# Moving the first weight splits from two attention turns to two cross attention turns, and reordering two expert starts

**Profile.** The page is one execution under the profiler, slowest core; times in us unless marked ns, Lnnn a source line. Parts: engine busy times, 40 slices in busy tenths (PEclk is TensorE's granted clock), DMA queues, the critical chain, the costliest instruction groups (busy, mean ns, idle before and its releaser), DMA issues.

```text
span 755.7 us, 15692 instructions
## 1 busy us (share of the span) xinstructions
PE 683.4 (90%) x5692; PEld 554.8 (73%) x5692; DVE 537.6 (71%) x1097; ACT 314.9 (42%) x595; POOL 84.3 (11%) x126
## 2 busy tenths in 40 slices
PE   6998899998899889995888679999999999999994
PEld 4766778876677667884454557888888888888884
DVE  2687666676788676777488667677777777777776
ACT  2433456653445353332555454333433343333331
POOL 0000101111334320001234210000000000000001
PEclk9998999999999999998899889999999999999999
DMA  8501000000000002411000001244333443344321
GB/s 287 203 2 43 2 2 2 2 2 1 2 3 2 1 1 82 128 44 42 1 2 1 22 21 30 63 123 121 98 97 110 117 113 97 97 126 117 97 76 56
DMA packets 19329, 46.01 MB, mean 61 GB/s; under 512 B 2949, under 2 KB 7173, under 8 KB 19278
## 3 DMA queue, kind: packets, MB, share of 16 engines
q1 hardware_dynamic: 19278, 45.31, 20.3%
HBM read 43.96 MB, written 1.35 MB: 60 GB/s over the span
## 4 chain that ended last, share of the span: by engine, by line
PE 54%; DVE 10%; ACT 2%; issue 2%; POOL 0%; DVEq 0%; ACTq 0%
PE T L1480 18%; PE S L1480 17%; PE OB L1480 10%; PE M L1480 8%; DVE fm L1019 1%; DVE X L1326 1%; DVE OU L1144 1%; DVE bst L1333 1%; DVE fms L1012 1%; PE T L1627 1%; DVE OT L1162 0%; DVE O L1156 0%; ACT X L884 0%; PE S L1983 0%; DVE rec L1154 0%
## 5 line engine op out<-in xcount | busy, mean ns | idle before, releaser
L751 ACT ACTIVATE hidh<-PT 128x512 fp32r<-128x512 f32 x82 | 52.0, 635 | 115.8 <-DVE PT L1303 115.8
L1480 PE MATMUL S<-blkl,hidh 128*128 128x256 f32 x328 | 93.4, 285 | 2.7 <-DVE hidl L1308 2.7
L1480 PE MATMUL S<-blkh,hidh 128*128 128x256 f32 x328 | 92.8, 283 | 0.0
L1480 PE MATMUL S<-blkh,hidl 128*128 128x256 f32 x328 | 92.8, 283 | 0.0
L757 ACT ACTIVATE SM<-T 128x512 f32<-128x512 f32 x82 | 49.0, 597 | 102.6 <-PE T L1480 102.6
L1480 PEld LDWEIGHTS S<-blkl,hidh 128*128 128x128 f32 x328 | 62.5, 191 | 7.0 <-ACT hidh L751 3.1
L1119 DVE TENSOR_REDUCE mxp<-S 128x8 f32<-128x1024 f32 x48 | 56.6, 1221 | 12.8 <-PE S L1480 12.8
L1480 PEld LDWEIGHTS S<-blkh,hidh 128*128 128x128 f32 x328 | 62.6, 191 | 3.8 <-issue 0.2
L1480 PE MATMUL T<-HTl,blkh 128*128 128x512 f32 x164 | 64.9, 396 | 0.0
L1480 PE MATMUL T<-HTh,blkl 128*128 128x512 f32 x164 | 64.9, 395 | 0.0
L1480 PE MATMUL T<-HTh,blkh 128*128 128x512 f32 x164 | 64.8, 395 | 0.0
(11 more groups left out here) (261 smaller groups left out, 1495.5 us busy)
## 6 DMA issues: line engine op xcount, KB each, us to landing
PR<-route_w SPq DMA_DIRECT2D x62, 256.0 KB, 3.8
blk<-in_blocks SPq DMA_DIRECT2D x41, 384.0 KB, 3.9
PR<-route_w SPq DMA_DIRECT2D x6, 512.0 KB, 4.0
CTXT<-in_ctxT SPq DMA_DIRECT2D x1, 1024.0 KB, 8.9
CTX<-in_ctx SPq DMA_DIRECT2D x1, 1024.0 KB, 11.8
out<-X SPq DMA_DIRECT2D x4, 256.0 KB, 2.2
X<-in_x SPq DMA_DIRECT2D x1, 768.0 KB, 7.0
w_qk<-in_w_qk SPq DMA_DIRECT2D x2, 256.0 KB, 3.9
```

What stands on the lines that cost most here:

```text
L751: act.activation(hidh[half][:, :], hidm[half][:, :], ACT.Copy).then_inc(s_hh, 1)
L1480: return pe.matmul(out_, lhsT, rhs, start=start, stop=stop, **kw)
```

**Timings so far.**

| what | value |
|---|---|
| time, median of 3 runs | 760.71 us |
| the profiled execution: its time, its span | 757.65 us, 755.7 us |
| TensorE matmul, VectorE, ScalarE busy (share of the span) | 683.4 us (90%), 537.6 us (71%), 314.9 us (42%) |
| granted TensorE clock, mean of the span | 0.975 |
| TensorE's and VectorE's share of the chain that ended last | 54%, 10% |
| split of one weight block: mask `blkm` (VectorE), low part `blkl` (VectorE), copy `blkh` (ScalarE), median of 41 | 555 ns, 952 ns, 830 ns |
| first mask (ATTN0, turn 5), second mask (turn 6) | at 56.05 us, at 67.80 us |
| transposed tokens of the second group: last copy ends; their logits start on TensorE; the logits reach SBUF | 454.67 us, 455.98 us, 458.30 us |

**Computes.**

```python
x = _layernorm(x + _L0_attn_ref(x, ...))           # ATTN0
x = _layernorm(x + _L0_xattn_ref(x, ctx_2048, ...))  # XATTN0
x = _layernorm(x + _L0_ffn_ref(x, ...))            # MLA0, ROUTE0, RULE0, MOE0
x = _layernorm(x + _L1_attn_ref(x, ...))           # ATTN1
x = _layernorm(x + _L1_xattn_ref(x, ctx_2048, mask))  # XATTN1
x = _layernorm(x + _L1_ffn_ref(x, ...))            # ROUTE1, RULE1, MOE1

def expert_ffn(x, wg, wu, wd):                       # layer 0
    h = jax.nn.silu(x @ wg) * (x @ wu) / SCALING
    return h @ wd
shared = expert_ffn(x, sh_gate, sh_up, sh_down)
for e in range(NR):
    combined = combined + w[..., e:e + 1] * expert_ffn(x, r_gate[e], r_up[e], r_down[e])
```

**Modification.** Three edits. (1) The split of blocks 0 and 1 of the first experts leaves the start of turns 5 and 6 (ATTN0). VectorE now issues it late in the turns in which sequences 3 and 4 of XATTN0 are `now`, between the layer norm of the sequence before and the features of the sequence after; ScalarE issues its copies one turn later each, after the copy of the values. (2) At the first experts' second block ScalarE issues Silu of unit 3 right after the high part of unit 2, ahead of the copy of the next block; TensorE issues unit 2's down product ahead of unit 3's broadcast. (3) At the second experts' start the second group's logits go ahead of both the up and the gate product of the shared block, where they stood between them.

```diff
@@ walk
-                    if name == "moe0" and ahead is not None and n in (5, 6):
-                        ahead(n - 5)
@@ ScalarE
-            def ahead(n):
+            def early_block(n):
                 splitter(MOES["moe0"])(n, n, 1)
...
                 def unit(half, u, slot, k):
-                    if not (isinstance(u, int) and u == 2):
+                    if not (isinstance(u, int) and u in (2, 3)):
                         silu(half, u)
                     hidden_high(half, u)
+                    if isinstance(u, int) and u == 2:
+                        silu(1, 3)
...
                 if now and now[0] is not MLA0:
                     values(*now)
+                if now in ((XATTN0, 4), (XATTN0, 5)):
+                    early_block(now[1] - 4)
                 if late_t(after):
                     x_t(*after)
@@ VectorE
-            def ahead(n):
+            def early_block(n):
                 split, low = splitter(MOES["moe0"])
                 split(n, n, 1)
                 low(n, n, 1)
...
                 if router(old) and not now:
                     logits(*router(old))
+                if now in ((XATTN0, 3), (XATTN0, 4)):
+                    early_block(now[1] - 3)
                 if after and after[0] is XATTN0:
                     reference_features(*after)
@@ TensorE
                     down(1, 1, 0)
+                    down(0, 2, 1)
                     broadcast(1, 3, first_expert)
-                    down(0, 2, 1)
                     gate_up(0, 4, 0, 2)
...
                 route(1)
+                group_logits(1)
                 gate_up = stages(MOES["moe1"])[0]
                 wait(pe, ROUTE1, "ht", 0, 1)
                 wait(pe, ROUTE1, "ht_h", 0, 1)
-                gate_up(0, MOES["moe1"]["u0"], 0, 0, which=(1,))
-                group_logits(1)
-                gate_up(0, MOES["moe1"]["u0"], 0, 0, which=(0,))
+                gate_up(0, MOES["moe1"]["u0"], 0, 0)
```

More of the change, by code:

```diff
@@ L448, in blocks, with walk @@
                 block(n, u0 + 2 * n, n % 2, n // 2 + 1, nxt)
-        def walk(turn, eng, start=None, rule=None, experts=None, last=None, early=None, readout=None, ahead=None):
+        def walk(turn, eng, start=None, rule=None, experts=None, last=None, early=None, readout=None):
             for name, chain in (("moe0", [ATTN0, XATTN0, MLA0]), ("moe1", [ATTN1])):
@@ L915, in readout @@
                 group_exp(1)
-            walk(turn, act, start, rule, experts, readout=readout, ahead=ahead)
+            walk(turn, act, start, rule, experts, readout=readout)
         @block.vector
@@ L1470, in readout @@
                 combine(RULE1, 1)
-            walk(turn, dve, start, rule, experts, last, early=early, readout=readout, ahead=ahead)
+            walk(turn, dve, start, rule, experts, last, early=early, readout=readout)
         @block.tensor
```

**After the run.** The edit saved 0.82% of the run time.

The changed kernel takes 751.41 us (median of 20 runs, 747.98 to 753.0) and the kernel before 756.75 us (median of 20 runs, 752.62 to 761.3). The ratio is 0.9918, with a 95% interval of 0.9899 to 0.9938 (it is not the quotient of the two medians, which is 0.9929). Times 756.75 that is 6.2 us saved, between 4.7 and 7.6. The profiled execution of the changed kernel has a span of 751.0 us (before 755.7 us).

The account below looks back on a forecast made before the run. The prediction took ATTN0's turns as a loop through TensorE, VectorE and ScalarE, XATTN0 and the experts' steady blocks as TensorE-bound. Savings of 6.8 - 0.3 + 1.4 + 0.8 = 8.7 us turn 760.7 into 752.0 us, range 747 to 757.

Parts of the forecast that it names:

- The moved splits are free in XATTN0: XATTN0: mask and low part (1.51 us) fit VectorE's idle 1.92 us; ScalarE's 0.83 us copy barely fits a 1.06 us gap.
- the charge of 0.3 us: XATTN0: 0.3 us subtracted from the forecast saving for the two turns that take the splits.
- The way to end slower: XATTN0: splits hold up its busier turns by 2.09 us each and the clock falls: 14 us lost, 766 us; slower 0.03.
- ATTN0's saving of 6.8 us: ATTN0: without the splits, three turns of about 8.41 us, saving 2.09 + 3.60 + 1.07 = 6.8 us.
- The first experts' second block, 1.4 us: First experts' second block: early Silu and down product in front remove TensorE's 1.48 us wait, saving 1.4 us.
- The second experts' start, 0.8 us gained: Second experts' start: logits begin at 454.67 instead of 455.98 us, moving up the tokens' low part; 0.8 us left.

**Why the prediction was right, and where its sum was off.**

**The main cause: the splits stood inside ATTN0's turns, which had no room for them.** In ATTN0 a turn goes round TensorE, VectorE and ScalarE in 8.4 us, with TensorE busy for 8.05 of them. With both splits moved to XATTN0 and nothing else changed, the kernel took 751.52 us against 756.97, a ratio of 0.9931 (0.9896 to 0.9965): 5.2 of the 6.2 us of the whole change, whose time is 751.41 us. The prediction put it down to a split on VectorE inside the loop. That is right, but the wait of the kernel before ran by way of ScalarE: its copy of the block waited 1.98 us for VectorE's mask and stood ahead of its copy of the values, and for the values TensorE waited 2.06 us, in the second such turn 2.11:

```profile
56.63 0.84 ACT L736 ACTIVATE blkh<-blkm 128x768 fp32r<-128x768 f32 x1 [1.98 <-DVE blkm L1231]
...
57.38 0.37 ACT L660 ACTIVATE VA<-M 128x256 f32<-128x256 f32 x1
...
58.00 0.41 PE L1503 MATMUL M<-CONST,X 128*128 128x128 f32 x2 [2.06 <-ACT VA L660]
```

VectorE's part holds the turn up as well. With only ScalarE's copies moved aside, the mask and low part, 1.51 us, stood ahead of the maxima, TensorE waited 1.50 us for these, and the two turns were still 1.45 and 1.49 us longer, 2.94 us together. With both parts in place the two turns cost 2.10 + 1.88 = 3.98 us at a clock of 1.00, in one execution. TensorE has no further wait for the maxima there, so the two hold-ups overlap and don't add up; what ScalarE's copy costs alone was not run. The rest is the clock that falls behind these waits.

**The moved splits are free in XATTN0: right, and the charge of 0.3 us was not needed.** The prediction read idle time of 1.92 us on VectorE and 1.06 us on ScalarE at the places where the parts go, and split times of 1.51 and 0.83 us. After, 0.47 and 0.33 us of idle time are left, still ended by TensorE, and the turns keep 9.77 us. The way to end slower, that the splits hold up XATTN0's turns instead and add 14 us, did not come about.

**ATTN0's saving of 6.8 us: right mechanism, a size that varies.** The sum was taken from one execution, in which the turns gave 6.73 us back, as forecast. In a second execution of the same ATTN0 code the three turns cost only 5.19 us more than without the splits. TensorE's two waits were the same, 2.06 and 2.11 us; the clock was at 0.82 in one turn, where the first execution had 0.83 and 0.86 in two. The part of the term that came from the clock, about 2.7 of 6.8 us, should have carried a range.

**The first experts' second block, 1.4 us: right, a little small.** The prediction was that Silu, which queued behind a copy, and the down product put in front would take away TensorE's wait of 1.48 us, and that the blocks behind it would keep the gain. From the router weights' transposes to the end of the first layer norm statistics behind these experts it took 64.16 us in all four traces with this edit, and 65.90 or 65.91 us in all four without: 1.75 us. Which of its two reorderings, Silu's or the down product's, brings it was not told apart.

**The second experts' start, 0.8 us gained: wrong, it loses about 1.15 us.** The step that failed is that the logits could begin 1.31 us earlier and so "moves up the low part of the tokens": it let the logits take no longer than the 1.9 us of the trace before. In that trace the up product stood ahead of the logits, and the clock rose during it. Put first, the logits ran at the lower level: 3.64 and 3.65 us in the two executions. They did begin earlier, 2.88 us behind the second group's transposes in place of 4.04, but the low part was ready later, 9.96 us behind them in place of 9.38. TensorE's wait of 1.61 us for it vanished from the trace only because TensorE was slower itself. The stretch from the second group's transposes to the second half's up product took 10.92 and 11.33 us with the logits first and 9.43 to 10.49 us in four executions with the logits between the products, 11.13 against 9.98 in the mean. In the total the loss is at the edge of the noise: this edit alone gave 757.86 us against 756.97, a ratio of 1.0033 (1.0000 to 1.0065). It is the clock and not the order: with matmuls of no use put into TensorE's waits ahead, the granted clock was 1.00, the logits took 1.97 us, and the order with the logits first was the shorter one, 7.87 against 8.26 us, with a wait for the low part of 0.19 against 1.58 us. Even so its gain is 0.4 us and not 0.8.

**The sum.** By the terms as measured in the traces it is 5.2 to 6.7, plus 1.75, minus 1.15: 5.8 to 7.3 us, against 6.2 by the ratio and 8.7 in the prediction. That the predicted time of 752.0 us lies within 0.6 us of the measured 751.41 is luck: it was counted from 760.71 us, the median of three runs, and the kernel before has a median of 756.75 us over 20, so a start 4.0 us too high made up for a saving 3.4 us too large by the medians. The gain by ratio, 0.8%, fell within the 1% to which the prediction gave 0.35; it held a gain of over 1% for likelier, at 0.62.

What stays open is how much of each kernel's spread over its runs comes from which stage's clock: only one execution of each kernel has a trace.

**What to carry to other kernels.**

Work put ahead of time belongs where its engine is already waiting for the one that bounds the stage; read that idle time, and what ends it, in the very turn, and not from the engine's share of the span. Follow a wait back through every engine that it passes: here TensorE waited for ScalarE, and ScalarE for VectorE, and taking away one of the two left most of the hold-up. Before pulling matmuls forward to the end of a stretch full of waits, look at the granted clock there: here whatever came first ran at the lower level, and the durations read from behind the rise didn't hold. A term that contains clock loss, read from one execution, is a range.

**What the runs showed of the hardware.**

The granted clock stayed at 0.50, which is 1.2 GHz, the lower of its two levels, through a stretch of the changed kernel in which TensorE was busy for 5.40 of 6.20 us (transposes, then the logits), behind a stage in which TensorE waited 0.33 to 1.29 us at a time:

```profile
445.70:451.90 6.20, 5.40 (x24) 4.76 (x24) 2.68 (x9) 2.37 (x5) 0.00 (x0) 0.50 0.01 3
```

The Trainium skill, "TensorE: Matmul & The Clock Gate", Part 1, puts it so: "the default state is throttled, and activity releases the throttle." In the stretch above, TensorE was active and the clock stayed low all the same; the runs with the filled waits agree with the sentence: the clock was 1.00 in the stretch from the second group's transposes on, where it was 0.57 without the filling.

The same code meets the lower level in different places from one execution to the next. Between the second and third token copies of MLA0, in code that no edit touches, four of eight executions took 10.65 us at a granted clock of 1.00 and four 12.22 to 12.26 us at 0.86. The third token copy of ATTN0 came at 22.70 to 23.88 us in six executions and at 25.93 and 26.23 us in two; in these two the second sequence's product with `w_qk` took 2.07 us, in the six others 1.16. The profile's clock column reads 1.00 there, so that this was the lower level is inferred from the durations and not shown by it. The same page and part of the Trainium skill says that the number of slow matmuls at the start differs from run to run of one kernel, and these starts agree with that as far as the durations tell it.

Filling the waits ahead of the second experts with 21 matmuls that nobody reads shortened the changed kernel: its ratio to the kernel before is 0.9857 with them (0.9817 to 0.9897, four runs) and 0.9918 without (0.9899 to 0.9938).
